# A graph network on one core: layer 3's sums with paired blocks side by side, a last stage that transposes them in place, and dense matmuls of ones ahead of six stages

### What is the reference?

```python
y0 = x0 @ lin1_w0 * a * inv_mul
y1 = jnp.einsum('nuc,uv->nvc', x1, lin1_w1) * a[:, :, None] * inv_mul
...
mid0 = w_a * xg0 * ea0
mid1 = w_b * jnp.einsum('euc,ec->eu', xg1, ea1) * INV_SQRT3
mid2 = (w_c * xg0)[:, :, None] * ea1[:, None, :]
mid3 = (w_d * ea0)[:, :, None] * xg1
mids = jnp.concatenate([mid0, mid1, mid2.reshape(-1, 3 * MUL), mid3.reshape(-1, 3 * MUL)], axis=1)
agg = jax.ops.segment_sum(mids, edge_dst, num_segments=n)
...
o0 = (z0a @ lin2_w00 + z0b @ lin2_w01) * a * inv2
o1 = (einsum('nuc,uv->nvc', z1a, lin2_w10) + einsum('nuc,uv->nvc', z1b, lin2_w11)) * a[:, :, None] * inv2
out0 = c_s * s0 + c_x * o0
out1 = c_s * s1 + c_x * o1
```

### What was edited?

- Ahead of its weights' arrival, TensorE runs `hold_clock(pe, net, 4)` in each of the four table stages and in the routing stage, and 3 of these matmuls in the last stage: 128 x 512 products of ones into a bank that nothing reads.
- The 8 blocks of layer 3's sums are kept with the two of a pair side by side, so that messages and PSUM blocks are addressed with other strides. The counts of instructions and elements stay.
- `node_stage` is replaced by `last_stage`: it is unrolled, transposes the sums where they stand (the four ScalarE copies are gone), copies them out of PSUM on ScalarE in place of VectorE, and has rings of 3 in place of 2.

```diff
@@ -1199,6 +1199,7 @@
                         if after:
                             pe.wait_ge(s_after, t - 1)
                     products(pe, cols(t), product[t % 2], beside[t % 2]).then_inc(s_product, 1)
+                hold_clock(pe, net, 4)
                 pe.wait_ge(s_w, 16 * loads)
                 if make_w:
                     make_w(pe, made).then_inc(s_made, 1)
@@ -1257,94 +1258,75 @@
                 staggered(T, *steps)
 
 
-def node_stage(net, tag, chunks, load, stage, products, finish, steps=0, store=None, before=None, rows_to=None):
-
-
-
-
-
-
-
-
-    with net.phase(tag) as ph:
-        rows = [ph.sb(f"rows{b}", [P, chunks * Q]) for b in (0, 1)]
-        cols = [ph.sb(f"cols{b}", [Q, chunks, P]) for b in (0, 1)]
-        turned, product = net.bank[0:2], net.bank[2:4]
-        s_w, s_staged, s_turned, s_copied = ph.sem("w"), ph.sem("staged"), ph.sem("turned"), ph.sem("copied")
-        s_product, s_finished, s_step = ph.sem("product"), ph.sem("finished"), ph.sem("step")
-        s_stored, s_before, s_kept = [ph.sem("stored0"), ph.sem("stored1")], ph.sem("before"), ph.sem("kept")
-        loads = load(None, ph, None)
+def last_stage(net, sums, parts, out):
+
+
+
+
+    RING = 3
+    with net.phase("last") as ph:
+        cols = [ph.sb(f"cols{b}", [Q, 4 * P]) for b in range(RING)]
+        rows = [ph.sb(f"rows{b}", [P, STORE, D]) for b in (0, 1)]
+        w = ph.sb("w", [Q, 2, MUL])
+        turned, product = net.bank[0:RING], net.bank[RING:2 * RING]
+        s_w, s_turned, s_copied = ph.sem("w"), ph.sem("turned"), ph.sem("copied")
+        s_product, s_finished, s_stored = ph.sem("product"), ph.sem("finished"), [ph.sem("stored0"), ph.sem("stored1")]
         with ph.block() as block:
             @block.sync
             def _(sp):
-                load(sp, ph, s_w)
-                if rows_to:
-                    for g in range(T // STORE):
-                        sp.wait_ge(s_before, STORE * g + STORE)
-                        for of in SPREAD:
-                            sp.dma_start(tiles_of(rows_to[0], STORE * g)[of],
-                                         rows_to[1][of, STORE * g:STORE * (g + 1), :]).then_inc(s_kept, 16)
-                    sp.wait_ge(s_kept, 32 * (T // STORE))
-                if store:
-                    def body(g, b, first):
-                        sp.wait_ge(s_finished, STORE * g + STORE)
-                        for of in SPREAD:
-                            sp.dma_start(tiles_of(store[0], STORE * g)[of], store[1][b][of, :, :]).then_inc(s_stored[b], 16)
-                    for_tiles(sp, T // STORE, body)
-                    for b in (0, 1):
-                        sp.wait_ge(s_stored[b], 32 * (T // STORE // 2))
+                for k, h, n in ((0, 0, "00"), (0, 1, "01"), (1, 1, "10"), (1, 0, "11")):
+                    sp.dma_start(w[MUL * h:MUL * (h + 1), k, :], net.a["L3_gnn_lin2_w" + n][:, :]).then_inc(s_w, 16)
+                for g in range(T // STORE):
+                    sp.wait_ge(s_finished, STORE * (g + 1))
+                    for of in SPREAD:
+                        sp.dma_start(tiles_of(out, STORE * g)[of], rows[g % 2][of, :, :]).then_inc(s_stored[g % 2], 16)
+                for b in (0, 1):
+                    sp.wait_ge(s_stored[b], 32 * (T // STORE // 2))
 
             @block.scalar
             def _(act):
-                def body(t, b, first):
-                    if before:
-                        act.wait_ge(s_before, t + 1)
-                    if not first:
-                        act.wait_ge(s_turned, t - 1)
-                    stage(act, t, rows[b]).then_inc(s_staged, 1)
-                for_tiles(act, T, body)
+                for t in range(T):
+                    act.wait_ge(s_turned, t + 1)
+                    if t >= RING:
+                        act.wait_ge(s_product, t - RING + 1)
+                    act.activation(cols[t % RING][:, :], turned[t % RING][:, 0:4 * P], ACT.Copy).then_inc(s_copied, 1)
 
             @block.tensor
             def _(pe):
-                def turn(t, b, first):
-                    pe.wait_ge(s_staged, t + 1)
-                    for c in range(chunks):
-                        mm = pe.transpose(turned[b][:, c * P:(c + 1) * P], rows[b][:, c * Q:(c + 1) * Q],
+                def turn(t):
+                    if t >= RING:
+                        pe.wait_ge(s_copied, t - RING + 1)
+                    of = node_row(sums, t)
+                    for c in range(4):
+                        mm = pe.transpose(turned[t % RING][:, c * P:(c + 1) * P], of[:, c * Q:(c + 1) * Q],
                                           net.ident[0:P, 0:P])
                     mm.then_inc(s_turned, 1)
 
-                def body(t, b, first):
+                def apply(t):
                     pe.wait_ge(s_copied, t + 1)
-                    if not first:
-                        pe.wait_ge(s_finished, t - 1)
-                    products(pe, cols[b], product[b]).then_inc(s_product, 1)
-                pe.wait_ge(s_w, 16 * loads)
-                for_tiles(pe, T, body, ahead=((1, turn),))
+                    if t >= RING:
+                        pe.wait_ge(s_finished, t - RING + 1)
+                    for c in range(4):
+                        mm = pe.matmul(product[t % RING][0:P, c * MUL:(c + 1) * MUL], cols[t % RING][:, c * P:(c + 1) * P],
+                                       w[:, min(c, 1), :], start=(c == 0), stop=True, skip_group_check=True)
+                    mm.then_inc(s_product, 1)
+
+                hold_clock(pe, net, 3)
+                pe.wait_ge(s_w, 64)
+                staggered(T, (2, turn), (0, apply))
 
             @block.vector
             def _(dve):
-                def copy(t, b, turn):
-                    dve.wait_ge(s_turned, t + 1)
-                    to, of = cols[b % 2][:, :, :].rearrange("p c n -> p (c n)"), turned[b % 2][:, 0:chunks * P]
-                    if "bias" in net.got:
-                        ins = dve.tensor_scalar(to, of, net.got["bias"][:, :], None, ALU.add)
-                    else:
-                        ins = dve.tensor_copy(to, of)
-                    ins.then_inc(s_copied, 1)
-
-                def body(t, b, turn):
+                for t in range(T):
                     dve.wait_ge(s_product, t + 1)
-                    if store and b % STORE == 0 and not is_zero(turn):
-                        dve.wait_ge(s_stored[b // STORE], 32 * turn)
-                    step = Chain(dve, s_step, t * steps)
-                    row = store[1][b // STORE][:, b % STORE, :] if store else None
-                    finish(dve, step, t, row, product[b % 2]).then_inc(s_finished, 1)
-                    assert step.n == steps
-                def prior(t, b, turn):
-                    before(dve, t).then_inc(s_before, 1)
-                dve.wait_ge(s_w, 16 * loads)
-                for_tiles(dve, T, body, ahead=((4, prior), (1, copy)) if before else ((1, copy),), ring=2 * STORE,
-                          turns=True)
+                    if t >= 2 * STORE and t % STORE == 0:
+                        dve.wait_ge(s_stored[t // STORE % 2], 32 * (t // (2 * STORE)))
+                    row, po, xr = rows[t // STORE % 2][:, t % STORE, :], product[t % RING], node_row(net.x, t)
+                    scale = net.rc[:, t:t + 1]
+                    dve.scalar_tensor_tensor(row[:, 0:MUL], po[0:P, 0:MUL], scale, xr[:, 0:MUL], ALU.mult, ALU.add)
+                    dve.scalar_tensor_tensor(row[:, MUL:D].rearrange(parts, c=3),
+                                             po[0:P, MUL:D].rearrange("p (c u) -> p c u", c=3), scale,
+                                             xr[:, MUL:D].rearrange(parts, c=3), ALU.mult, ALU.add).then_inc(s_finished, 1)
 
 
 def loader(*items):
@@ -2008,11 +1991,11 @@
                         pe.wait_ge(s_hot[w // BLOCK % RB], 16 * (w // BLOCK // RB) + 16)
                     pe.wait_ge(s_msg, w + 1)
                     m, out = msg[w % RM], banks[w % len(banks)][0:P, :].rearrange("p (b n) -> p b n", n=MUL)
-                    pe.matmul(out[:, 0:4, :], hot[w // BLOCK % RB][:, w % BLOCK, 0:P], m[:, 0:4, :], start=True, stop=False,
+                    pe.matmul(out[:, 0:8:2, :], hot[w // BLOCK % RB][:, w % BLOCK, 0:P], m[:, 0:4, :], start=True, stop=False,
                               skip_group_check=True)
                     pe.wait_ge(s_hots, w + 1)
                     for c in range(3):
-                        mm = pe.matmul(out[:, 4 + c:8:3 - c, :], hots[w % RM][:, c, :], m[:, 4:6 + c:1 + c, :],
+                        mm = pe.matmul(out[:, 1:4 + 2 * c:2 + 2 * c, :], hots[w % RM][:, c, :], m[:, 4 + c:8:3 - c, :],
                                        start=False, stop=(c == 2), skip_group_check=True)
                     mm.then_inc(s_sum, 1)
 
@@ -2031,8 +2014,8 @@
                     m = msg[w % RM][:, :, :]
                     wv = weight[w % RW][:, 0:4 * MUL].rearrange("p (b n) -> p b n", n=MUL)
```

(36 more changed lines are left out.)

### Where does the old version spend its time?

One profiled execution on the slowest core, in us unless ns is written; L12 is line 12 of the kernel. 1 busy time (PEld: TensorE's weight loads), 2 busy tenths in 40 slices (PEclk: granted clock), 3 DMA queues, 4 the chain that ended last, 5 costly groups with the idle time before them and its releaser, 6 DMA issues. The chain is left out here.

```text
span 5585.6 us, 104178 instructions
## 1 busy us (share of the span) xinstructions
PE 4501.9 (81%) x22584; PEld 3548.1 (64%) x22584; DVE 3655.9 (65%) x11519; ACT 1963.4 (35%) x6147; POOL 3599.6 (64%) x3935
## 2 busy tenths in 40 slices
PE   4667777878899987777777877777666799999998
PEld 3545555557799975555555655554333788888887
DVE  7556666666311228455555556667777799999996
ACT  1322222222322225222222252221001777777774
POOL 0167777774566641777777747777776377777771
PEclk9888999996999999889999988888877899999998
DMA  6155555552799984555555546666554588888884
GB/s 188 59 141 150 148 151 150 151 153 71 272 338 336 337 272 108 143 150 148 151 151 151 153 118 202 201 203 186 161 163 130 152 259 260 260 258 260 259 257 94
DMA packets 688910, 1046.80 MB, mean 187 GB/s; under 512 B 210428, under 2 KB 532826, under 8 KB 687665
## 3 DMA queue, kind: packets, MB, share of 16 engines
q0 software_dynamic: 174048, 461.21, 29.9%
q1 hardware_dynamic: 270449, 411.16, 23.6%
q10 hardware_dynamic: 243904, 168.82, 9.8%
HBM read 809.10 MB, written 237.32 MB: 187 GB/s over the span
## 5 line engine op out<-in xcount | busy, mean ns | idle before, releaser
L856 POOL DMA_INDIRECT agg_msg<-table,src_c x2346 | 2223.6, 948 | 714.3 <-issue 689.6
L964 PE MATMUL bank<-agg_msg,agg_hot 128*125 x4992 | 1658.9, 445 | 737.8 <-SPq L1059 488.8
L964 PEld LDWEIGHTS bank<-agg_msg,agg_hot 128*125 128x125 f32 x4992 | 997.7, 215 | 1305.6 <-issue 1148.7
L882 DVE TENSOR_TENSOR acc<-acc,bank 125x256 f32 x2496 | 1048.8, 420 | 735.8 <-PE bank L964 712.7
L1984 POOL DMA_INDIRECT tp_src<-table,tp_idx x832 | 807.1, 970 | 295.6 <-issue 251.2
L1998 ACT ACTIVATE tp_hots<-tp_hot,tp_weight 128x125 f32<-128x125 f32 x2496 | 813.5, 390 | 276.7 <-PE bank L2015 237.4
L864 DVE TENSOR_SCALAR agg_hot<-iota_i,dst_p 128x126 f32<-128x126 f32 x2496 | 770.6, 310 | 53.6 <-PEq L1119 29.2
L2015 PEld LDWEIGHTS bank<-tp_msg,tp_hots 128*125 128x125 f32 x4992 | 680.5, 189 | 47.8
L2015 PE MATMUL bank<-tp_msg,tp_hots 128*125 128x128 f32 x4992 | 685.1, 274 | 0.0
L2049 DVE TENSOR_TENSOR acc<-acc,bank 125x512 f32 x832 | 632.0, 760 | 2.1 <-issue 1.3
L992 ACT ACTIVATE agg_made<-bank,agg_made 128x128 f32<-128x128 f32 x786 | 289.0, 368 | 846.3 <-PE bank L944 788.7
(11 more groups left out here) (359 smaller groups left out, 5393.0 us busy)
## 6 DMA issues: line engine op xcount, KB each, us to landing
tp_weight<-edge_rows SPq DMA_DIRECT2D x832, 130.0 KB
edge_rows<-agg_made ACTq DMA_DIRECT2D x262, 390.0 KB, 3.6
acc<-in_L_w_laid_dram SPq DMA_DIRECT2D x162, 512.0 KB
acc<-in_L_gnn_w_dram SPq DMA_DIRECT2D x162, 512.0 KB
kept_hots<-acc ACTq DMA_DIRECT2D x208, 252.0 KB
tp_hot<-kept_hots SPq DMA_DIRECT2D x208, 252.0 KB, 4.0
agg_msg<-table,src_c POOLq DMA_INDIRECT x2346, 3.0
table<-tab_out SPq DMA_DIRECT2D x40, 560.0 KB
```

Of the source, the lines that this page charges most:

```text
L856: pool.indirect_dma_start(out=msg[:, c % RING_C, 0:D], out_offset=None, in_=table[:, :], in_offset=bass.IndirectOffsetOnAxis(ap=net.src_c[ ...
L882: dve.tensor_tensor(row, row, bank[0:P, 0:D], ALU.add).then_inc(s_add, 1)
L964: pe.matmul(net.bank[w % BANKS][0:P, 0:sums], hot[w % HOTS][:, 0:P], node_row(msg, slots[w]), start=True, stop=True).then_inc(s_sum, 1)
```

### How long did it take before?

| | |
|---|---|
| time, median of 3 runs | 5576.71 us (5556.56 to 5605.39) |
| the profiled execution | 5587.22 us, span 5585.6 us |
| mean granted TensorE clock | 0.909 |
| TensorE (PE) busy | 4501.9 us, 81% |
| VectorE (DVE) busy | 3655.9 us, 65% |
| ScalarE (ACT) busy | 1963.4 us, 35% |
| GpSimd (POOL) busy | 3599.6 us, 64% |

### What did the forecast say?

TensorE was taken to bind the last and routing stages at half clock, ScalarE or VectorE the table stages. Last stage 12, routing 12, delay -2 and tables 3 sum to 25 us less: 5550 us, range 5515 to 5582.

### Faster or slower?

Run time went down by 0.56%.

The changed kernel takes 5552.45 us (median of 18 runs, 5547.54 to 5583.36) against 5588.56 us (18 runs) for the kernel before on the same chips: ratio 0.9944, 95% interval 0.9931 to 0.9956, so 31 us less by the ratio. The ratio is not the quotient of the two medians, which lie 36 us apart; the means lie 29 us apart.

What follows compares the result with a forecast made beforehand.

Steps and rivals of the forecast that it cites:

- The time of 5550 us: Whole kernel: 25 us less, giving 5550 us, range 5515 to 5582; within 1% at 0.86.
- The routing stage: Routing stage: four matmuls may raise the clock from 0.50; 1.2 us a tile, not 1.6, some 20 us less, counted 12.
- both odds: Routing stage: full clock given 6 in 10 with the burst; without it, 80 us of work had not raised the clock.
- The 2 us of delay: Routing stage: dense matmuls begun at half clock may delay its start by 2 us, taken off the gain.
- both terms: Last stage: 9 us from holding full clock over the weights' wait, perhaps 3 us from fewer copies; 12 us together.
- the 9 us: Last stage: three dense matmuls in the 7.4 us wait keep full clock; 98 records take about 10.5 us, not 20.
- The layout and the edge products: Layer 3's edge products: blocks only relabelled, columns, passes and bytes kept; nothing counted.
- The table stages: Four table stages: already mostly at 0.94 to 0.95, bound by ScalarE or VectorE; 3 us less together.
- The strongest way to be slower: Half-clock bursts delay each stage's first transposes without keeping the clock; strided blocks cost 832 windows 0.03 us each; about 5605 us.

### Why was the prediction right, and where a step of it was not?

The main cause of the 31 us is TensorE's clock in the routing stage, ahead of which the change puts a burst: four dense 128 x 512 matmuls of ones. With its transposes at 1.00 for all or nearly all of its length the stage takes 45.4 to 46.7 us from first to last (four traces); at 0.50 for all or nearly all of it, 71.6 to 74.3 us (four traces). The experts' first transpose follows at 1400.1 to 1400.7 us in the first four and at 1427.2 to 1430.8 in the others, 26.5 us or more later. Each of the eight traces agrees with its own time: the four at full clock took 5546 to 5561 us, the four at half clock 5578 to 5587. The change doesn't switch the clock on; it moves the odds. Over kernels with the four dense matmuls ahead of that stage, 36 of 41 executions were in the lower group (below 5571 us); over three variants without them, 10 of 34. The difference holds on each of the two chips on which these variants ran (16 of 18 against 8 of 24, and 5 of 5 against 2 of 10). Of the kernel before itself, whose upper group begins at 5582 us, 4 of 18 were below it in the main comparison, and 15 of 63 in all. That is 0.88 less 0.29, times 27 us: 16 us; with 15 of 18 and 4 of 18 it is 16 as well. The last stage gives 11.7 us and the first table stage 2 to 3: together 30, an estimate from single traces and shares, against 31 by the ratio and 29 by the means.

The parts measured alone add up to more than the whole. That one burst ahead of the routing stage, put into the kernel before, gave the ratio 0.9946 (30 us), and the burst ahead of the old last stage alone 0.9969 (17 us). One reason may be a third group that the sum leaves out: 22 of 63 executions of the kernel before took over 5594 us, and only 2 of 75 of the changed kernel and its six variants. No such execution was profiled, so what costs them their time is open. The old last stage's slow start, 19 and 24 us long in its two traces, is a candidate that no run shows.

**The time of 5550 us: in part luck.** The prediction took 25 us from a median of three runs, 5576.71 us. Over 18 runs the kernel before has 5588.56, 12 us more, and the gain was 31. A start that was too low and a gain that was too small met at 5550, near the measured 5552.45.

**The routing stage: right in kind, with the rate too low and both odds off by as much.** The prediction gave 20 us for a stage that keeps the clock, at 6 in 10: 12 us, and 16 came. The rate was mis-sized: it held VectorE and the chain of ranks to bind at 1.2 us a tile, near VectorE's busy time at half clock (1.13 to 1.18 us a tile between 1300 and 1330 us in the four traces). At full clock a tile took 0.93 us (46.7 us over 50), with VectorE busy 7.78 of 8 us. VectorE's time was no fixed floor: two of its instructions have longer records in the traces at half clock. Here they are from 1300 to 1330 us, first in the kernel before, at 0.50, then in the changed kernel without its last stage's burst, at 1.00:

```profile
L1527 DVE TENSOR_TENSOR moe_pick<-moe_top_i,moe_twos 125x128 bf16<-125x128 uint32 x19 | 7.9, 413 | 0.0
L1411 DVE SCALAR_TENSOR_TENSOR acc<-acc,root_in 125x256 f32<-125x256 f32 x10 | 6.6, 661 | 0.0
```

```profile
L1509 DVE TENSOR_TENSOR moe_pick<-moe_top_i,moe_twos 125x128 bf16<-125x128 uint32 x31 | 9.1, 293 | 0.0
L1392 DVE SCALAR_TENSOR_TENSOR acc<-acc,root_in 125x256 f32<-125x256 f32 x16 | 7.6, 477 | 0.0
```

All four traces at half clock have 390 to 414 and 654 to 662 ns there, all four at full clock 293 to 294 and 477 to 478; why is open. So the gain of a stage that keeps the clock is 27 us and not 20. The odds were taken as zero without the burst, because 80 us of unbroken work hadn't raised the clock in the one trace at hand. But with that burst taken away from the changed kernel 4 of 12 executions were fast, and the profiled one had its clock up 4 us after the first transpose. So the odds moved from 0.29 to 0.88 and not from 0 to 0.6: by the same 0.6, which is luck. One trace showed one of two habits. The 2 us of delay that the prediction took off for a burst begun at half clock did not come: the first transpose was at 1288.3 us, against 1288.9 before.

**The last stage: both terms right, their independence not.** The prediction gave 9 us to the three dense matmuls and 3 to the copies that went; 11.7 us came. From the last edge product on, the old stage took 87.5 us (89.9 in a second trace), 78.7 with the burst alone, and the new stage with the burst 75.8: 8.8 us and then 2.9. But in the new stage without the burst it took 76.7 and 77.7 us (two kernels). So there the burst is worth 1 to 3 us, and the reshaped stage 10. The cost was the clock all the same: the old stage ran 19 and 24 us at 0.50 after its first transpose, the new one 5 without a burst. The step that failed is that the 9 us needed the three matmuls, which would carry the full clock over the wait for the weights. The clock fell during the wait with the burst too, and was back 1.9 us before the first transpose; and the new stage without the burst had it back 5 us after. Why the new stage brings the clock up sooner is open. It starts with 12 transposes in a row, where the old one has 8 and a weight load that then waits 0.4 us for a copy, but no run varied this alone, nor the copies, the unrolling or the rings of 3.

**The layout and the edge products: right.** Nothing was counted for them, and they took 1082.3 us after and 1082.6 before. Over the other traces it was 1081.6 us in both with the old layout and 1081.5 to 1085.6 in the four with the new; no run changed the layout alone.

**The table stages: 3 us forecast, 2 to 3 measured**, all in the first.

**The strongest way to be slower** had the bursts delay their stages by running at half clock. In the profiled execution the routing stage's burst did run at half clock but for its end, and fitted into the wait ahead of the stage, since the first transpose came no later.

Open: what decides, from one execution to the next, whether the routing stage gets the full clock. In the profile of the change it had it for 6 us and lost it after TensorE had waited 0.65 and 0.59 us. With a dense matmul laid into each of these two gaps six of six executions were in the lower group (ratio 0.9932), which is in favour of the gaps but not enough to show it, since 15 of 18 were without them.

### What carries over to other kernels?

Look for stages with TensorE busy all of the time at a granted clock of 0.50: there the fix may be a few dense matmuls laid into the wait ahead of the stage, and one line gave 0.5% here. A burst that itself starts at half clock can still pay, as long as the clock is up when the real work begins. One trace cannot tell whether such a stage is always slow or only mostly: list the times of many executions, look for groups, and profile one of each before a gain is credited to a line. Take each remedy away by itself, since two of them can be paying for the same microseconds. And set a forecast against the median of many executions: three were 12 us off here, half of the gain that was forecast.

### What did the hardware show that was not expected?

- TensorE kept the lower clock through unbroken work: 20 of 20 us busy at 0.50 in the routing stage, for over 70 us, while in the changed kernel with that stage's burst taken away the same instructions were at 1.00 within 4 us. The Trainium skill, page "TensorE: Matmul & The Clock Gate", section "Part 1: The HAM clock gate", says that the default state is throttled and activity releases the throttle, and that the point of transition moves by up to half a microsecond from run to run. In the routing stage it moved far more: 4 us after the first transpose in one trace, and not within over 70 us of work in others.
- VectorE durations moved by 94 ns with no time of the stage behind them. The sum into the accumulator took 764 ns in the kernel before and 670 in the same kernel with only the routing burst added:

```profile
L2049 DVE TENSOR_TENSOR acc<-acc,bank 125x512 f32 x707 | 539.8, 764 | 0.6 <-issue 0.2
```

```profile
L2050 DVE TENSOR_TENSOR acc<-acc,bank 125x512 f32 x707 | 473.6, 670 | 0.6 <-issue 0.2
```

The two instructions beside it moved by as much (636 against 541 ns, and 368 against 274). In the changed kernel, with the other layout, the sum took 677 ns, so the layout isn't what sets it. In all three profiles these instructions start 1.27 us apart, and the stage is as long to within 1 us. The Trainium skill, page "Perfetto Trace Analysis", section "Summary: the profiler window per engine type", says that a VectorE window reaches to the acknowledgement of the write, which would let the record grow without the work; no run here shows that by itself.
